# The first tap of a depthwise convolution moved from VectorE to ScalarE

## What was changed

ACT reads each projected bank twice: once as before into `raw`, and once into `t`, scaled per channel by the last tap of `conv_w`. The bank is freed after the second read. DVE's first operation of each tile, the multiply by that tap, is gone; it adds the other three. The semaphore `s_conv` counts 12 instead of 16 steps per half.

```diff
--- before.py
+++ after.py
@@ -893,7 +893,7 @@
                     if kind == "P":
                         i = TILES.index(s[1])
                         if i >= 2 or h.later:
-                            act.wait_ge(s_conv, h.A(16, 4 * i - 4))
+                            act.wait_ge(s_conv, h.A(12, 3 * i - 3))
                         if i == 0:
                             act.wait_ge(ld_w[a], h.loads_a(32))
                             if h.later:
@@ -901,13 +901,16 @@
                                 act.wait_ge(half_done["pe"], h.before())
                         if i == 2 and h.later:
                             act.wait_ge(s_ttf, h.A(2, 0))
+                        t = {"k": qk[a][:, 1, :], "q": qk[a][:, 0, :], "v0": vT[:, 0, :], "v1": vT[:, 1, :]}[s[1]]
                         for hf in range(2):
                             ps, done = content(h, (*s, hf))
                             at = TAPS - 1 + hf * BLK
-                            nc.scalar.activation(raw[i % 2][:, at:at + BLK], ps[:], ACT.Copy).then_inc(done, 1)
+                            nc.scalar.activation(raw[i % 2][:, at:at + BLK], ps[:], ACT.Copy)
+                            nc.scalar.activation(t[:, hf * BLK:(hf + 1) * BLK], ps[:], ACT.Copy,
+                                                 scale=cw[a][:, TILE_COL[s[1]], TAPS - 1:TAPS]).then_inc(done, 1)
                     elif kind == "conv":
                         i = TILES.index(s[1])
-                        act.wait_ge(s_conv, h.A(16, 4 * i + 4))
+                        act.wait_ge(s_conv, h.A(12, 3 * i + 3))
                         t = {"k": qk[a][:, 1, :], "q": qk[a][:, 0, :], "v0": vT[:, 0, :], "v1": vT[:, 1, :]}[s[1]]
                         nc.scalar.activation(t, t, ACT.Silu).then_inc(s_silu2, 1)
                         if i == 1:
@@ -1058,10 +1061,9 @@
                                 dve.wait_ge(half_done["pe"], h.before())
                         if i == 2 and h.later:
                             dve.wait_ge(s_ttf, h.A(2, 0))
-                        v.tensor_scalar(t, raw[i % 2][:, TAPS - 1:TAPS - 1 + SEQ], w[:, TAPS - 1:TAPS], None,
-                                        ALU.mult).then_inc(s_conv, 1)
                         for j in range(1, TAPS):
-                            dve.wait_ge(s_conv, h.A(16, 4 * i + j))
+                            if j > 1:
+                                dve.wait_ge(s_conv, h.A(12, 3 * i + j - 1))
                             k = TAPS - 1 - j
                             v.scalar_tensor_tensor(t, raw[i % 2][:, k:k + SEQ], w[:, k:k + 1], t, ALU.mult,
                                                    ALU.add).then_inc(s_conv, 1)
@@ -1294,7 +1296,7 @@
                         g_.memset(t, 0.0).then_inc(s_zero, 1)
                     elif kind == "I":
                         g = s[1]
-                        pool.wait_ge(s_conv, h.A(16, 16))
+                        pool.wait_ge(s_conv, h.A(12, 12))
                         waited_alone(pool)
                         g_.tensor_copy(XF[g], ipat[:, 0, :].unsqueeze(1).to_broadcast([P, GU, 64])).then_inc(s_xi, 1)
                     elif kind == "X":
```

## The program it belongs to

```python
B, S, D = (2, 1024, 256)          # after the inputs are redrawn
HQK, HV, HD = (16, 32, 128)
K = 4
mixed_qkvz = jnp.einsum('bsd,od->bso', x, W_qkvz)
...
qkv = jnp.concatenate([q.reshape(Bq, Sq, -1), k.reshape(Bq, Sq, -1), v.reshape(Bq, Sq, -1)], axis=-1)
xc = jnp.swapaxes(qkv, 1, 2)
yc = jax.lax.conv_general_dilated(xc, conv_w[:, None, :], (1,), [(K - 1, 0)], feature_group_count=conv_dim)
qkv = jax.nn.silu(jnp.swapaxes(yc, 1, 2))
...
core = _chunk_gated_delta_rule(q, k, v, g, beta)
```

## Where the time went without the edit

| | |
|---|---|
| median of 3 runs | 3385.26 us (3382.33 to 3389.3) |
| profiled execution, own time | 3389.68 us |
| its span | 3387.9 us |
| PE busy | 2814.3 us, 83% |
| DVE busy | 2355.1 us, 70% |
| ACT busy | 1894.8 us, 56% |
| POOL busy | 1225.0 us, 36% |
| mean granted TensorE clock | 0.937 of full speed |

### Profiler output for the unedited kernel

The page is one execution under the profiler, slowest core; times in us unless marked ns, Lnnn a source line. Parts: engine busy times, 40 slices in busy tenths (PEclk is TensorE's granted clock), DMA queues, the critical chain, the costliest instruction groups (busy, mean ns, idle before and its releaser), DMA issues. The chain is left out here.

```text
span 3387.9 us, 66800 instructions
## 1 busy us (share of the span) xinstructions
PE 2814.3 (83%) x22030; PEld 1962.6 (58%) x22030; DVE 2355.1 (70%) x5182; ACT 1894.8 (56%) x4545; POOL 1225.0 (36%) x1544
## 2 busy tenths in 40 slices
PE   5578888888888888888888878888888888889999
PEld 4356665666665666666665656666666666654443
DVE  4577777777776777777777777777777777643222
ACT  1366666666665666666666666666666666531110
POOL 0243444444444444444444344444444444410000
PEclk6799999999999999999999999999999999978999
DMA  2221111222111222211121111221111221110000
GB/s 64 60 46 39 40 45 43 47 47 46 43 40 44 47 47 47 47 41 40 47 46 46 34 45 43 47 47 45 42 42 44 47 47 40 46 68 0 7 6 13
DMA packets 462796, 141.83 MB, mean 42 GB/s; under 512 B 360137, under 2 KB 443337, under 8 KB 457700
## 3 DMA queue, kind: packets, MB, share of 16 engines
q1 hardware_dynamic: 462436, 137.37, 17.0%
HBM read 92.48 MB, written 44.83 MB: 41 GB/s over the span
## 5 line engine op out<-in xcount | busy, mean ns | idle before, releaser
L730 PE MATMUL pp<-hT,wq 128*128 128x512 f32 x1024 | 480.0, 607 | 21.7 <-DVE XI L1255 14.5
L1327 POOL TENSOR_SCALAR ff<-oss,rq 128x2 f32<-128x2 f32 x256 | 104.9, 410 | 813.8 <-ACT t L1014 802.1
L1305 POOL TENSOR_TENSOR XI<-raw,XI 128x512 f16<-128x512 f32 x192 | 222.2, 1157 | 326.4 <-ACT XI L970 323.9
L730 PEld LDWEIGHTS pp<-hT,wq 128*128 128x128 f32 x1024 | 187.8, 193 | 230.6 <-issue 173.5
L907 ACT ACTIVATE raw<-pp 128x512 f32<-128x512 f32 x256 | 148.7, 593 | 269.3 <-PE pp L730 268.9
L827 PE MATMUL bk<-S,qk 128*128 128x256 f32 x512 | 175.7, 425 | 133.0 <-DVE S L1205 120.8
L761 PE MATMUL pp<-identity,stash 128*128 128x128 f32 x512 | 113.3, 381 | 179.0 <-ACT stash L912 179.0
L876 PE MATMUL pp<-onT,wo 128*128 128x512 f32 x512 | 251.5, 614 | 1.3 <-ACT onT L1029 0.9
L859 PE MATMUL pp<-wz,hT 128*128 128x256 f32 x1024 | 252.0, 390 | 0.0
L1066 DVE SCALAR_TENSOR_TENSOR qk<-raw,cw,qk 128x1024 f32<-128x1024 f32 x192 | 246.7, 1285 | 6.8
L1066 DVE SCALAR_TENSOR_TENSOR stash<-raw,cw,stash 128x1024 f32<-128x1024 f32 x192 | 246.7, 1285 | 6.9
(11 more groups left out here) (205 smaller groups left out, 6888.9 us busy)
## 6 DMA issues: line engine op xcount, KB each, us to landing
stash<-gate_rows SPq DMA_DIRECT2D x32, 1024.0 KB, 5.1
n_rows<-stash SPq DMA_DIRECT2D x128, 256.0 KB, 2.2
wq<-in_wqkv SPq DMA_DIRECT2D x32, 512.0 KB, 3.2
wz<-in_wz SPq DMA_DIRECT2D x32, 256.0 KB, 3.5
wo<-in_wo SPq DMA_DIRECT2D x32, 256.0 KB, 4.2
block_inverses<-WH SPq DMA_DIRECT2D x64, 128.0 KB, 1.8
NB<-n_rows SPq DMA_DIRECT2D x32, 128.0 KB, 3.0
Tw<-block_inverses SPq DMA_DIRECT2D x256, 16.0 KB, 2.8
```

The lines of the kernel that those rows point to most:

```text
L730: last = mm(ps[:], wq[a][:, kt, co:co + HD], hT[:, kt, at:at + BLK], start=(kt == 0), stop=(kt == KT - 1))
L1305: g_.tensor_tensor(blocks(XI[l - 1], size, 0, 1, 0), XF[g].rearrange("p u (q e) -> p u q e", e=size), blocks(XI[l - 1], size, 0, 0, 0), AL ...
```

## A guess before measuring

No engine was taken as full: work cycles between DVE, ACT and PE, with the convolutions on that cycle. Savings on k, q and v1, less v0's loss, were put at about 1.4 us times 32, 45 us: 3342 us, between 3312 and 3370.

## On the chip

Change in run time: -0.77%.

| | before | after |
|---|---|---|
| median | 3384.82 us | 3358.76 us (3355.22 to 3360.65) |
| profiled execution, own time | 3389.68 us | 3359.18 us |
| span | 3387.9 us | 3357.4 us |
| DVE busy | 2355.1 us | 2266.8 us |
| ACT busy | 1894.8 us | 2029.7 us |

The medians are of four runs each. The ratio of after to before is 0.9923, 95% interval 0.9908 to 0.9937: 26 us faster, or 0.81 us for each of the 32 halves. DVE lost 88 us of work, ACT gained 135 us, and PE, with the same instructions, is busy 13 us longer.

The account below looks back on a forecast made before the run.

Parts of the forecast that it names:

- k 0.79: k convolution: DVE runs decay and convolution without pause, ACT's copies long done, so the dropped multiply saves 0.79 us per half.
- q 0.57: q convolution: ACT waited about 1.3 us per half for k and q together; 0.57 us of it, for q, is saved.
- v1 0.3: v1 convolution: DVE starts directly behind ACT's last copy, so 0.79 - 0.5 = 0.3 us is saved on the chain to PE.
- v0 as it is worded: v0: ACT 1.0 us later against 0.40 us slack gives back 0.4 to 0.6 us; DVE's 0.79 us mostly kept for KK.
- DVE bounds the k and q convolutions: In the k and q convolutions DVE is the engine others wait for; one multiply less per tile saves 0.79 us each time.
- What comes earlier at v1 passes through to the end of the half: Behind v1: time gained there passes on through the block solve and the X and M levels; no separate size given.
- The strongest way to the other side: ACT's four extra microseconds per half delay yl, y and K; net loss 0.5 us per half, about 3400 us; slower given 0.07.

## Looking back

### Why the prediction was right, and which terms were off

The main cause of the measured 26 us is a gain less a cost, both measured. DVE's multiply, taken away with no second read on ACT, brought the kernel from 3386 to 3288 us, 98 us less. ACT's second reads, put back on top of that, gave 71 us of it back and ended at 3359 us. In the traces the reads cost 2.14 us in each of the loop's 30 halves (a half is the work on one key head of one batch entry, with four tiles k, q, v0 and v1). Four parts make it up: 0.61 us of waiting ahead of v0, 0.61 us behind v0 by a low clock of PE, 0.58 us of waiting ahead of v1, and 0.35 us ahead of the k norm. The forecast was 3342 us within 3312 to 3370, net 1.4 us per half; the time fell inside, at 0.81 us per half.

The sum did not follow from its own terms. With k 0.79, q 0.57, v1 0.3 and v0 as it is worded, 0.79 kept less 0.4 to 0.6 given back, it is about 1.9 us per half and 3325 us; the 1.4 us comes out only if v0 loses about a quarter of a microsecond. So it is partly luck that the forecast stood as near as 17 us to the measured time.

- **DVE bounds the k and q convolutions: right.** From the start of decay (the step of DVE ahead of k) to k convolved the half took 9.05 us before and 8.33 after, 0.72 us less where 0.79 was forecast; q took 0.86 us less.
- **q saves 0.57 us, because ACT waited that much for it: right without the reads, too high with them.** Without any second read, the way from decay to the k norm became 1.52 us shorter, against 0.79 + 0.57 = 1.36 forecast for k and q, and ACT's waits for DVE there fell from 37.9 us in the whole run to 2.4. With the reads it became only 1.13 us shorter, 0.41 us beyond the 0.72 of k. The forecast took ACT's extra reads of k and q as without cost. They are done in time for DVE, but ACT reaches the Silu of k, the transposed k and the Silu of q later. With the second reads of k and q alone left out the kernel took 3336 instead of 3359 us, of which 13 us lie in the loop's halves.
- **v0 gives back 0.4 to 0.6 us, and DVE's 0.79 us is mostly kept behind it: this is the step that failed.** The stretch that ends with v0 convolved became only 0.18 us shorter, since DVE now waits 0.50 us for ACT there, and from there to the first KK product (K with k and q, the next work of DVE on this head) it took 1.70 us instead of 1.20. So v0 lost 0.32 us per half where by the words of the forecast it kept 0.2 to 0.4. The second read holds the PSUM bank that PE needs for the second half of the K transposes, and PE stands still 0.33 us in every half. By itself that cost nothing on this way: in 17 of 30 halves it was 1.09 us, as long as with no second read. In the other 13 the granted clock fell to half in the z projection behind that gap, eight matmuls took 3.1 to 3.6 us instead of 2.0, and the way was 2.50 us. The forecast has no term for the clock. In all, the z projection of this step took 77.6 us in 30 halves against 60.6 before, 17 us more.
- **That the held bank goes with the low clock there is shown.** In the kernels with no second read, with v0 put back, and with v0's tap made from the copy so that the banks come free early, the gap was gone and the step ran at full clock in 30 of 30 halves. In those that had the gap (the changed kernel, one with filler matmuls ahead, one with the read for v alone and, in 24 of 30 halves, one with the read added to the kernel before) it was slow in 7 to 16. With the banks freed early, and ACT's work about as long, the kernel took 3348 us, 11 us less. Why so short a gap should matter to the clock, and why in some halves only, no run tells.
- **The low clock was moved rather than added.** The mean granted clock is 0.937 before and after. Before, low stretches fell on the transposes of k in 8 halves, and in 6 they began at the K transposes (1.97 us instead of 1.09) and reached the start of the z projection (2.2 to 2.35 us). No bank was held there, but PE waited 0.53 us for DVE ahead of the K transposes in 22 of 30 halves, all 6 among them. So a short wait at this place met the low clock before the change too, and the bank is one way to get such a wait. With no second read both waits were gone and the mean clock was 0.949. A low stretch that falls where DVE is working anyway costs little: when the second read was added to the kernel before, the z projection was long in 7 halves and the KK products came only 0.03 us later on average.
- **v1 saves 0.3 us on the chain to PE: right in kind, somewhat high.** It saved 0.21 us. DVE waits 1.13 instead of 0.55 us for ACT, so the read costs 0.58 us there; two copies in a row had suggested 0.5. A scaled read takes 0.68 us against 0.60 for a copy, and 0.57 us from start to start against 0.48.
- **What comes earlier at v1 passes through to the end of the half: right.** The stages behind v1 took 44.54 us before and 44.45 after.
- **The strongest way to the other side, that ACT's four extra microseconds outweigh DVE's saving: the mechanism is real, its size was not.** Added to the kernel before by themselves, the reads cost 51 us, and on top of the kernel without DVE's multiply 71 us; DVE's saving of 98 us is larger than either.

Two pages of the Trainium skill bear on this. "TensorE: Matmul & The Clock Gate", section "A second HAM failure mode: psum-queue depth-cycling", reports a bf16 kernel in which PE idled briefly between groups of matmuls, as it cycled through PSUM banks, and its clock swung between the two levels. The trace agrees that a short wait for a bank can go with the low clock: 0.33 us of waiting stood ahead of all 13 slow z projections, and none of 30 was slow once the banks came free early. "VectorE: DVE Perf Modes", section "The perf-mode tier table (the rule you actually need)", says that a tensor_scalar in fp32 from SBUF runs at twice the rate of a tensor_tensor; it has no row for the scalar_tensor_tensor that the other three taps use. The trace agrees in direction: the removed multiply took 0.75 us, each of the three that stay 1.285 us. So the change took away DVE's cheapest operation of the four.

### What to carry to other kernels

Before work moves from a busy engine to an idler one, measure the two halves of the move apart: here the removal was worth 98 us and the addition cost 71 us, and only the difference of 26 us shows in the kernel. The two don't simply add: the same reads cost 51 us in the kernel that still had the multiply. An extra read of a PSUM bank cost twice here, as time on the reader and as a bank that comes free later; reading the copy of v0 in SBUF instead left the reader's time about as it was and gave 11 us back. And where the clock swings, look at which step the low stretch falls on, not at its mean over the run.

### What the hardware showed that was not expected

- A wait of PE of 0.33 us in the K transposes went with half clock on the matmuls behind it: in 7 to 16 of 30 halves in the four kernels with it, in none of 30 in the three changed kernels without it. In the kernel before, a wait of 0.53 us ahead of the K transposes, right behind 16 matmuls of one column, went with a low stretch that began there in 6 halves:

```profile
647.26 1.84 PE L738 MATMUL tx<-ones,N 128*128 128x1 f32 x16
649.63 1.97 PE L745 MATMUL pp<-identity,ktok 128*128 128x128 f32 x8 [0.54 <-DVE ktok L1079]
```

  A wait of 0.53 us some matmuls later, just ahead of the z projection in the kernel that frees the banks early, did no such harm, nor did waits of about 0.3 us ahead of the K transposes in 7 halves of the kernel with v0 put back.
- Three matmuls put into an earlier wait of PE to keep it busy left the low clock where it was (16 of 30 halves) and gained nothing, 3366.9 against 3358.8 us; the three 128x512 fp32 matmuls ran as six passes and took 2.74 us.
- ACT takes 0.68 us for 128x512 fp32 with a scale per partition and 0.60 us without.
